# Two graph layers over 32 graphs: the loop of every engine at six steps a round instead of two

## The diff under test

The loop's body is written with `STEPS` steps instead of two, and `STEPS` is 6. Of the 18 steps in the loop none is added or dropped: 3 rounds of 6 instead of 9 rounds of 2. The steps written out, the order of tasks, the tiles and the semaphores stay as they are. The step k of round i stands for graph 6i + 11 + k, so the register is multiplied by 6 and by 3 instead of by 2 and by 1.

```diff
-        OPENING, CLOSING = 10, 7
+        OPENING, CLOSING, STEPS = 10, 7, 6
...
             def at_register(i, base):
-                return lambda k: (2 * i + (base + k), i + (base + k) // 2, (base + k) % 2)
+                return lambda k: (STEPS * i + (base + k), STEPS // 2 * i + (base + k) // 2, (base + k) % 2)
 
             first = 11
-            pairs = (B - AHEAD - first) // 2
+            rounds = (B - AHEAD - first) // STEPS
             opening()
             for g in range(OPENING - AHEAD, first):
                 step(at_number(g))
-            with eng.Fori(0, pairs) as i:
-                step(at_register(i, first))
-                step(at_register(i, first + 1))
-            for g in range(first + 2 * pairs, B + BEHIND - CLOSING):
+            with eng.Fori(0, rounds) as i:
+                for k in range(STEPS):
+                    step(at_register(i, first + k))
+            for g in range(first + STEPS * rounds, B + BEHIND - CLOSING):
                 step(at_number(g))
             closing()
```

## What the kernel has to compute

```python
h = jnp.maximum(_layernorm(x), 0.0)
# attention: q, k, v = split_heads(h @ W.T + b), 8 heads of 32
scores = jnp.einsum('bhqd,bhkd->bhqk', q, k) * scale
scores = jnp.where((adj == 0)[None, None], -jnp.inf, scores)
attn = jax.nn.softmax(scores, axis=-1)
out = jnp.einsum('bhqk,bhkd->bhqd', attn, v)
x = x + (merge_heads(out) @ Wo.T + bo)
h = jnp.maximum(_layernorm(x), 0.0)
# neighbours
mi = jnp.einsum('bkd,od->bko', h, Wi)
mj = jnp.einsum('bkd,od->bko', h, Wj)
x = x + deg[None, :, None] * (mi + b) + jnp.einsum('ij,bjo->bio', a, mj)
```

## Baseline

| | |
|---|---|
| time, median of 3 (lowest to highest) | 578.91 us (578.86 to 578.94) |
| profiled execution, its time | 578.73 us |
| profiled execution, its span | 576.9 us |
| granted TensorE clock, share of full speed | 1.00 |
| TensorE matmuls busy | 558.2 us (97%), 7,972 |
| TensorE weight loads busy | 488.5 us (85%), 7,972 |
| ScalarE busy | 508.1 us (88%), 1,450 |
| VectorE busy | 481.3 us (83%), 1,790 |
| GpSimd busy | 346.5 us (60%), 382 |
| chain that ended last | PE 83%, DVE 6%, ACT 5%, issue 4% |
| code moved on instruction queues q8 and q14 | 0.56 and 0.16 MB |

### One profiled run, no edit

The page is one execution under the profiler, slowest core; times in us unless marked ns, Lnnn a source line. Parts: engine busy times, 40 slices in busy tenths (PEclk is TensorE's granted clock), DMA queues, the critical chain, the costliest instruction groups (busy, mean ns, idle before and its releaser), DMA issues.

```text
span 576.9 us, 22889 instructions
## 1 busy us (share of the span) xinstructions
PE 558.2 (97%) x7972; PEld 488.5 (85%) x7972; DVE 481.3 (83%) x1790; ACT 508.1 (88%) x1450; POOL 346.5 (60%) x382
## 2 busy tenths in 40 slices
PE   7899999999999999999999999999999999999986
PEld 7777889988888988888988888988888998888775
DVE  5999989888888988888888888988888897777765
ACT  4899999999898998999899899999989999889971
POOL 1347396567755657766567766556766555753542
PEclk9999999999999999999999999999999999999999
DMA  7210111101111101111101121110111110111101
GB/s 243 63 39 11 50 57 56 51 10 58 57 55 55 54 4 52 55 55 55 55 21 34 55 55 55 55 35 19 55 55 56 56 54 8 37 57 39 39 20 37
DMA packets 28710, 28.45 MB, mean 49 GB/s; under 512 B 1776, under 2 KB 28528, under 8 KB 28656
## 3 DMA queue, kind: packets, MB, share of 16 engines
q1 hardware_dynamic: 28656, 27.73, 15.8%
HBM read 19.34 MB, written 8.39 MB: 48 GB/s over the span
## 4 chain that ended last, share of the span: by engine, by line
PE 83%; DVE 6%; ACT 5%; issue 4%; POOL 1%; DMA 0%; DVEq 0%; ACTq 0%; POOLq 0%
PE banks L1215 31%; PE banks L1208 13%; PE banks L1316 11%; PE banks L1328 9%; PE banks L1295 9%; PE banks L1230 5%; PE banks L1372 5%; ACT PT L472 2%; ACT PR L463 2%; DVE PR L743 2%; DVE bn L760 1%; DMA X<-in_x 0%; ACT GT L518 0%; DVE MN L743 0%; DVE mv L767 0%
## 5 line engine op out<-in xcount | busy, mean ns | idle before, releaser
L463 ACT ACTIVATE PR<-PR,MN 128x256 f32<-128x256 f32 x512 | 254.2, 508 | 5.4 <-DVE MN L743 5.4
L743 DVE CUSTOM_DVE_ANT_0 PR<-banks,mask 128x256 f32<-128x256 f32 x512 | 184.9, 420 | 12.8 <-PE banks L1295 12.3
L472 ACT ACTIVATE PT<-banks 128x1024 f32<-128x1024 f32 x128 | 128.3, 1025 | 2.1 <-PE banks L1316 1.9
L463 ACT ACTIVATION_READ_ACCUMULATOR PR<-PR,MN 128x1 f32 x512 | 102.2, 200 | 0.0
L336 POOL TENSOR_SCALAR ve<-mv 128x2 f32<-128x2 f32 x31 | 7.1, 228 | 149.0 <-DVE mv L767 149.0
L1316 PE MATMUL banks<-idn,PR 64*128 64x64 f32 x2048 | 82.5, 225 | 1.3 <-issue 1.3
L346 POOL TENSOR_SCALAR XN<-X,mv,rs 128x256 f32<-128x256 f32 x62 | 75.4, 1226 | 7.3 <-POOL rs L338 7.3
L1316 PEld LDWEIGHTS banks<-idn,PR 64*128 64x128 f32 x2048 | 71.9, 139 | 7.8 <-issue 2.5
L305 POOL TENSOR_SCALAR XN<-X,mv,rs 128x256 f32<-128x256 f32 x58 | 70.6, 1227 | 0.7 <-POOL rs L295 0.7
L1328 PE MATMUL banks<-PT,V 128*32 128x256 f32 x1024 | 68.5, 385 | 0.8 <-DVE MN L743 0.4
L1295 PEld LDWEIGHTS banks<-K,Q 32*128 32x128 f32 x1536 | 50.4, 184 | 20.8 <-ACT PT L472 7.8
(11 more groups left out here) (96 smaller groups left out, 1028.1 us busy)
## 6 DMA issues: line engine op xcount, KB each, us to landing
X<-in_x SPq DMA_DIRECT2D x32, 256.0 KB, 3.6
XB<-in_x SPq DMA_DIRECT2D x32, 256.0 KB, 2.9
out<-other_raw SPq DMA_DIRECT2D x31, 256.0 KB, 2.9
other_raw<-in_other_weights SPq DMA_DIRECT2D x1, 1024.0 KB, 7.4
qk_raw<-in_qk_weights SPq DMA_DIRECT2D x1, 512.0 KB, 3.9
adj_both<-in_adjacency SPq DMA_DIRECT2D x1, 512.0 KB, 4.6
rows<-in_bias_rows SPq DMA_DIRECT2D x1, 384.0 KB, 7.9
out<-other_raw SPq DMA_DIRECT2D x2, 128.0 KB, 1.9
```

Source lines behind the costliest of these rows:

```text
L463: last = act.activation(PR[p][:, h, t], PR[p][:, h, t], ACT.Exp, scale=-1.0, bias=MN[p][:, h, t:t + 1], accum_out=DEN[p][:, h, t:t + 1])
L472: act.activation(PT[p][:, u], T_ps[u].rearrange("p g h n -> p g (h n)"), ACT.Copy).then_inc(pt_ok, 1)
L743: last = dve.tensor_tensor_reduce(out=PR[p][:, h, t], in0=S_ps[h][:, t], in1=mask[:, t], scale=1.0, scalar=3e38, op0=ALU.add, op1=ALU.min, ...
```

## Expected

The prediction took TensorE, busy almost without a gap, to set the time: 578.9 us, plus 4.6 us for two jumps' stalls, less 2.9 us for eight old gaps, gave 580.6 us, between 576.3 and 585.0.

## On the chip

New time over old: 1.0351, so slower.

The kernel takes 599.54 us (598.12 to 600.15) with six steps in the loop body, against 578.92 us (578.86 to 579.57) for the kernel before, run beside it: a ratio of 1.0351, with an interval of 1.0338 to 1.0363. It is slower by 20.6 us.

A forecast was written before the change was run, and what follows sets the result against it.

The forecast's parts named there:

- A jump back with the short body costs 0.36 us, by a gap of VectorE: First step of each round: VectorE stands 0.44 us, TensorE idles 0.21 us for late row minima; about 0.36 us per jump.
- the strongest way to a faster kernel: At the loop's jumps: longer body kept, or its start fetched ahead, so 576.7 us; faster was given 0.37.
- The short body is held between rounds; the long one perhaps not, and then each jump waits for a fetch: TensorE's loop code: four to five blocks are kept, about 13 blocks for six steps perhaps not, so jumps would stall.
- A fetch costs the 1.9 us in which a 128 KB transfer landed: At each jump back: a code fetch taken to cost 1.9 us, as the smallest of the large transfers.
- the worst case that was reckoned: At both jumps back: both engines' stalls in full, 3.8 us each jump, giving 583.6 us.
- The fetch is paid on TensorE alone, or again on VectorE some 5 us later: At each jump back: 1.9 us if only TensorE stalls, 3.8 us if VectorE stalls again some 5 us later.
- a middling 2.3 us: At each of the two remaining jumps back: the stall counted in the forecast, chosen between 1.9 and 3.8 us.

## Review

### Why the prediction was wrong: the jump was priced at a fifth of what it cost

The main cause of the 20.6 us is that the longer body no longer stays on the chip. At both jumps back TensorE and VectorE each stand still until the start of the body has been fetched again, and TensorE then works at half its clock for a while. The two steps behind the jumps took 27.55 and 29.17 us where 17.0 us is usual, 22.7 us too long together; the prediction had counted 2.3 us for each of them and got 10.6 and 12.2 us. With the six-step body on TensorE alone the kernel took 587.7 us, with it on VectorE alone 591.8 us, against 579.4 us before. With one round of 18 steps, the same kind of code with no jump, it took 576.7 us.

Point by point:

- *A jump back with the short body costs 0.36 us, by a gap of VectorE.* The size is right: without any jump the kernel is 2.7 us faster, and eight gaps of 0.36 us make 2.9 us. The reason is right for about half of it. In the run with the six-step body on TensorE alone VectorE kept its gap of 0.44 us, but the steps in which TensorE no longer jumped took 17.16 us instead of 17.33 us. By the saved jumps alone the change would have gained 2.2 us, and this was also the strongest way to a faster kernel. It fell because its condition fell: the body wasn't held.
- *The short body is held between rounds; the long one perhaps not, and then each jump waits for a fetch.* Right as a condition, and the case that came true: it is the cause of the outcome. Between 170 and 440 us TensorE's queue moved 1 block of code before and 33 after. The Trainium skill, "Runtime: NRT & Kernel Launch", section "Instruction fetch mechanics", says that a taken branch to a target outside the held window stops the engine until the page has come. The trace agrees: TensorE stood 2.68 us and VectorE 3.21 us at the first jump, with nothing else to wait for.
- *A fetch costs the 1.9 us in which a 128 KB transfer landed.* Wrong, too low. The stands of TensorE were 2.7 and 3.0 us in the changed kernel, and between 3.1 and 4.8 us with other bodies. VectorE stood twice at each jump, 3.2 us and then 1.7 us. A store's landing was a poor stand-in, and that one engine might wait twice at a jump wasn't considered. Even 3.8 us at both jumps, the worst case that was reckoned, gives 583.6 us against the 599.5 us measured.
- *The fetch is paid on TensorE alone, or again on VectorE some 5 us later; a middling 2.3 us stands for the jump.* Wrong. The 2.3 us had no row behind it, and it leaves out most of VectorE's stand. Both engines stand, VectorE some 9 us behind TensorE, and both stands count nearly in full: 2.7 + 4.7 = 7.4 us at the first jump. Measured apart, the six-step body costs 8.3 us on TensorE alone and 11.4 us on the four other engines (12.4 us on VectorE alone). The first two add up to 19.7 of the 20.6 us.
- *What was left out: the clock.* The sum has no term for it. After a stand the granted clock was 0.50 for some microseconds. The matmuls behind the first jump took 3.1 us longer for it. By the same reading of the chain the second jump lost about 4.5 us. A stand of TensorE of 3 us thus costs 4 to 5 us.

With the sizes as measured the sum closes: 22.7 us for the two jumps, less 8 x 0.36 = 2.9 us for the old gaps, makes 19.8 us. Another 1.0 us lies in the last step of each of the three rounds, which took 17.32 to 17.35 us instead of 17.0 us. That makes 20.8 us, beside the 20.6 us measured. Just before each of these steps VectorE stands 0.51 or 0.52 us at a place where 0.16 us is usual. It does so with VectorE's body alone at six steps as well, and not with TensorE's alone; why it stands there is open.

VectorE's second stand is a second fetch, as far as the times show it. With the six-step body on VectorE alone a block of code moved at 241.4 us and the engine went on 2.1 us later; the next moved at 244.0 us, and the engine came back from its second stand 2.1 us later again. Why one block doesn't bring enough code to go on is not shown.

### What to carry to other kernels

Look at the instruction queues of the trace before making a loop body longer. If they are silent during the loop, the body is held, and the jump is cheap (0.36 us here). Where one engine's body was no longer held, each of its jumps added 4 to 6 us to the time: 4.2 us with six steps and 5.4 us with four on TensorE, 6.2 and 5.9 us on VectorE. So either keep the bodies of TensorE and VectorE short enough to be held, or write the loop out in full: straight-line code was fetched at no visible cost (576.7 us against 579.4 us). The lengths between that were tried, four and six steps, were all slower (587.7 to 599.5 us). Price a stop of TensorE as its length plus the half clock behind it.

### What the runs showed of the hardware

- TensorE's body of two steps was held from round to round and that of four was not. The kernel with one round of 18 steps moved 35 blocks (0.57 MB) more than the one before for 16 more steps, so a step is an estimated 36 KB of TensorE's code. So about 70 KB were held, and about 140 KB weren't.
- VectorE held much less. With six steps on VectorE alone, blocks of 8.2 KB (0.28 MB in 34) moved near 271, 300 and 325 us, one in some 27 us, and a step takes 17 us; so a step is an estimated 5 KB of VectorE's code. A body of two steps, about 10 KB, was held, and one of four, about 20 KB, was not. The Trainium skill, "Runtime: NRT & Kernel Launch", section "Instruction fetch mechanics", gives 32 KiB for most engines and 128 KiB for TensorE. The run with four steps on VectorE differs from the first figure, as by the estimate its body is below 32 KiB and was fetched again; there the measurement decides. The second is neither borne out nor contradicted.
- TensorE's stand at a jump varied from 2.7 to 4.8 us. In six of the seven stands traced it went on some 2.7 us after a block of its code (16 KB) had moved, and what varied was the time until the block moved, from nothing to 1.0 us. In the seventh, the first one with four steps on TensorE, two blocks moved together and it went on 4.5 us later. Why is not shown.
- Longer bodies on ScalarE, GpSimd and SyncE cost nothing visible: 590.8 us with them, 591.8 us with VectorE's alone, though q14 moved 13 blocks more. The trace doesn't tell whose blocks these were.
